# Rounding a batch's integers ahead of the previous batch's relu in three steps, and one small GpSimd block one step later

### What does this kernel compute?

```python
x = x + xattn0(layernorm(x), ctx, ctx)            # stage 1, "a_" tiles
x = x + ffn0(layernorm(x), w_up, w_down)          # stage 2, "b_" tiles: the change
x = x + causal_attention(layernorm(x), ctx, ctx)  # stage 3, "c_" tiles
x = x + workspace_ffn(layernorm(x), ...)          # stage 4, "d_" tiles

def hbitlinear(x, w):                 # used twice in ffn0
    xh = fwht(x)                      # Hadamard transform of the last dimension
    scale = 127 / max(|xh|)           # per token
    xq = clip(round(xh * scale), -127, 127) / scale
    return einsum(xq, ternary(w))     # w rounded to -s, 0, s
def ffn0(x):
    h = hbitlinear(x, w_up)           # 512 -> 1024
    h = square(relu(h))
    return hbitlinear(h, w_down)      # 1024 -> 512
```

### What does the change do?

In ScalarE's steps 2, 3 and 4 both operations of the first rounding of batch k - 1 (batches 1, 2 and 3) are issued before the relu of batch k - 2. Before, the first of them came after the squares, and the second at the beginning of the next step. All other steps keep the old order. On GpSimd the block that sets the causal stage's constant and takes the first inverse root goes from step 10 to step 11, where it follows the low sums of batch 6.

```diff
@@ gpsimd
-            if t.k == 10:
+            if t.k == 11:
                 pool.memset(after.neg_half[:, :], -0.5).then_inc(after.preset, 1)
                 pool.wait_ge(after.preset, 1)
                 after.rstd_of(pool, 0)
@@ scalar
+        def rounded(t, back):
+            b, j = t.batch(back), t.slot(back, 8)
+            act.wait_ge(mul1_chain, 3 * b + 3)
+            at_least(act, q1_chain, 2 * b)
+            act.activation(rnd1[:, :], t1_ps[:, :], ACT.Copy, scale=mul1[:, j:j + 1], bias=ROUND).then_inc(q1_chain, 1)
+
+        def quantised(t, back):
+            b, i = t.batch(back), t.slot(back, 2)
+            act.wait_ge(q1_chain, 2 * b + 1)
+            at_least(act, q1T_filled, b - 1)
+            act.activation(q1[:, i, :], rnd1[:, :], ACT.Copy, bias=-ROUND).then_inc(q1_chain, 1)
+
         def step(t):
-            if t.exists(2):
-                (the body of quantised for batch k - 2)
+            early = 2 <= t.k <= 4
+            if t.exists(2) and not 3 <= t.k <= 5:
+                quantised(t, 2)
                 yield
...
+            if early:
+                rounded(t, 1)
+                yield
+                quantised(t, 1)
+                yield
             if t.exists(2):
                 b = t.batch(2)
                 act.wait_ge(hT_filled, b + 1)
                 at_least(act, sq_chain, 3 * b)
                 act.activation(relu[:, :], hT_ps[:, :, :], ACT.Relu).then_inc(sq_chain, 1)
                 yield
...
-            if t.exists(1):
-                (the body of rounded for batch k - 1)
+            if t.exists(1) and not early:
+                rounded(t, 1)
                 yield
```

More of the change, by code:

```diff
@@ L1306, in _ @@
         act.wait_ge(ffn.w_coef_done, 2)
-        def step(t):
-            if t.exists(2):
[L1309 to L1312, removed]
+        def rounded(t, back):
[8 more added lines that the diff above has]
+            act.activation(q1[:, i, :], rnd1[:, :], ACT.Copy, bias=-ROUND).then_inc(q1_chain, 1)
+        def step(t):
+            early = 2 <= t.k <= 4
+            if t.exists(2) and not 3 <= t.k <= 5:
+                quantised(t, 2)
                 yield
```

### Where does the old version spend its time?

The page is one execution under the profiler, slowest core; times in us unless marked ns, Lnnn a source line. Parts: engine busy times, 40 slices in busy tenths (PEclk is TensorE's granted clock), DMA queues, the critical chain, the costliest instruction groups (busy, mean ns, idle before and its releaser), DMA issues. The chain is left out here.

```text
span 535.0 us, 9753 instructions; the slowest of 8 cores (528.9 to 535.1 us)
## 1 busy us (share of the span) xinstructions
PE 480.3 (90%) x3382; PEld 233.0 (44%) x3382; DVE 392.8 (73%) x667; ACT 331.1 (62%) x819; POOL 251.5 (47%) x306
## 2 busy tenths in 40 slices
PE   1888999999999999978898799999989999998994
PEld 0232222222222222338787555555553836556461
DVE  4798999888998888227797668778875557657584
ACT  3537676787777887976877558788851225243222
POOL 1986617199900674767861324646414012021252
PEclk9998999999999999998999899999999999999998
DMA  8499492739758343524001003647400000000022
GB/s 178 67 196 215 86 179 75 145 90 242 136 67 111 54 139 102 154 97 124 1 16 46 2 2 86 197 121 193 133 1 1 2 0 2 1 1 2 0 80 78
DMA packets 40697, 45.79 MB, mean 86 GB/s; under 512 B 7194, under 2 KB 27082, under 8 KB 40650
## 3 DMA queue, kind: packets, MB, share of 16 engines
q1 hardware_dynamic: 39598, 44.02, 37.1%
q10 hardware_dynamic: 1052, 1.16, 0.7%
HBM read 27.57 MB, written 6.42 MB: 64 GB/s over the span
## 5 line engine op out<-in xcount | busy, mean ns | idle before, releaser
L620 DVE TENSOR_REDUCE a_neg_max<-banks 128x2 f32<-128x1024 f32 x128 | 150.9, 1217 | 22.7 <-PE banks L797 21.9
L849 ACT ACTIVATE a_P<-banks 128x512 f32<-128x512 f32 x256 | 135.6, 609 | 46.4 <-PE banks L762 45.2
L762 PE MATMUL banks<-a_Q,a_K 98*128 98x512 bf16 x256 | 80.0, 385 | 1.6 <-ACT a_P L849 0.5
L797 PE MATMUL banks<-a_K,a_Q 96*128 96x512 bf16 x256 | 76.8, 385 | 2.4 <-DVE a_neg_max L620 2.2
L736 PE MATMUL banks<-a_P,a_V 128*32 128x512 f32 x512 | 68.2, 611 | 0.0
L762 PEld LDWEIGHTS banks<-a_Q,a_K 98*128 98x128 bf16 x256 | 20.9, 96 | 82.9 <-ACT a_P L849 50.5
L1802 ACT ACTIVATE c_P<-banks,c_bias 128x128 f32<-128x128 f32 x128 | 45.6, 374 | 2.5 <-DVE c_bias L1639 2.4
L580 POOL TENSOR_SCALAR x_res<-x_res 128x1024 f32<-128x1024 f32 x8 | 29.0, 3626 | 13.2 <-ACT x_res L879 12.8
L797 PEld LDWEIGHTS banks<-a_K,a_Q 96*128 96x128 bf16 x256 | 22.8, 99 | 27.7 <-issue 4.0
L1634 DVE TENSOR_REDUCE banks<-banks 128x4 f32<-128x512 f32 x32 | 22.2, 693 | 10.2 <-PE banks L1712 10.1
L1802 ACT ACTIVATION_READ_ACCUMULATOR c_P<-banks,c_bias 128x1 f32 x128 | 27.3, 213 | 0.0
(11 more groups left out here) (296 smaller groups left out, 1077.5 us busy)
## 6 DMA issues: line engine op xcount, KB each, us to landing
a_Q<-a_q_split SPq DMA_DIRECT2D x42, 128.0 KB, 5.6
a_K<-a_k_split SPq DMA_DIRECT2D x42, 128.0 KB, 7.1
w_first_in<-in_x_dram SPq DMA_DIRECT2D x14, 256.0 KB, 5.7
heads_out<-a_out_sb SPq DMA_DIRECT2D x13, 256.0 KB, 2.1
w_third_in<-in_ctxT_dram SPq DMA_DIRECT2D x8, 256.0 KB, 7.7
x_res<-in_w_upT_dram SPq DMA_DIRECT2D x4, 512.0 KB, 11.6
x_res<-in_w_downT_dram SPq DMA_DIRECT2D x4, 512.0 KB, 8.2
c_KD<-in_ctxT_dram SPq DMA_DIRECT2D x32, 64.0 KB, 3.2
```

Of the source, the lines that this page charges most:

```text
L620: dve.tensor_reduce(neg_max[:, p, 2 * u:2 * u + 2], max_ps[u % 2][:, :, :], AX.X, ALU.max, negate=True).then_inc(max_taken, 1)
L762: pe.matmul(ring(s, use_of(k))[:, :], K[i][:, h, n:n + 128], Q[i][:, h, :], start=True, stop=True).then_inc(scores_filled, 1)
L797: last = pe.matmul(max_ps[u % 2][:, j, :], Q[i][0:KROW, h, m:m + 128], K[i][0:KROW, h, :], start=True, stop=True)
L849: act.activation(P[p][j][:, part, :], ring(s, use_of(k))[:, :], ACT.Exp, scale=SCALE).then_inc(exp_done, 1)
```

### What were the times without the change?

| | us |
|---|---|
| median of 3 runs | 537.84 (537.27 to 537.91) |
| the profiled execution's own time | 537.24 |
| span of its slowest core | 535.0 |
| PE / DVE / ACT / POOL busy | 480.3 / 392.8 / 331.1 / 251.5 |
| ACT idle ahead of the second rounding L1318, until DVE's multiplier | 16.1 over 8 |
| DVE idle ahead of the first sums L1142, until ACT's squares | 16.3 over 8 |
| POOL idle ahead of the causal variance L1470 | 45.3 over 8 |

### Faster or slower?

The edit hardly moved the run time (+0.39%).

The changed kernel takes 539.46 us (median of 15 runs, lowest 538.41); before takes 537.91 us in the same rounds. The ratio is 1.0039, 95% interval 1.0027 to 1.0051: slower, by about 1.5 to 2.7 us. The profiled execution took 538.51 us, its slowest core 536.2 us.

The account below looks back on a forecast made before the run. No engine was taken as full; the handing of one batch between ScalarE, VectorE and TensorE bounds the kernel. +1.4 us (held relu) and -0.6 (GpSimd) sum to +0.8: 537.84 to 538.6 us, range 536.9 to 540.1.

Parts of the forecast that it names:

- step 4: ScalarE's relu waits for a multiplier moved to about 253.8 us plus 1.15 us of operations, starting at 254.95, 1.4 us late.
- GpSimd part: Low sums go ahead of the first causal variance; normalisation starts 0.7 us sooner, TensorE gains 0.6 until ScalarE's cast binds.
- Integers that are ready earlier: On VectorE they pay only where it waits for them; the batch 3 clamp had VectorE's own queue ahead.
- Step 2: Batch 1's rounding and cast, about 0.65 us each, fit ScalarE's 1.27 us idle; VectorE's 0.71 us wait goes.
- Step 3: On ScalarE the multiplier ends near 244.6 us, 1.15 us of operations follow, the relu starts near 245.8: 0.2 us won.
- +1.4 us carried to the end of the stage: Ternary stage: nothing returns the 1.4 us delay of the held relu, so all of it reaches the stage's end.
- The rival named in the prediction: TensorE's first products clock higher, relu only 0.3 us late, GpSimd brings 1.3: 536.8 us; faster by over 0.2% held at 0.2.

### Why was the prediction half right?

The main cause of the measured outcome is the early rounding in step 4 of ScalarE. With it alone added to the kernel before, the time went from 537.86 to 541.45 us (ratio 1.0067, 1.005 to 1.0083); with it alone taken out of the changed kernel, from 539.46 to 536.43 us (ratio to before 1.0039, 1.0027 to 1.0051, then 0.9986, 0.9967 to 1.0005). It costs in two ways of nearly the same size, a held relu and a fall of TensorE's clock behind it, and the small GpSimd part pays about 1.5 us of it back.

The forecast was 538.6 us, within a range of 536.9 to 540.1; measured were 539.46 us and a ratio of 1.0039 (1.0027 to 1.0051), so the time lay in the range, 0.9 us above the forecast value. No change within 0.2% was held a little likelier than slower, and slower is what came. That the number came so near is in part luck: the loss in the ternary stage was forecast as 1.4 us and came as 3.5, the gain by GpSimd as 0.6 and came as 2.1, and the two misses nearly cancel. Point by point:

- **The relu of step 4 is held for its multiplier: right, its size short.** It was said that the multiplier ends after the relu could have begun, that the rounding and cast follow it, and that the relu starts at 254.95 us on the time of before's core 3, 1.4 us late. The last output copy of the stage before starts 0.36 us sooner in the changed kernel's core 7; with these added the relu started at 255.42, 1.88 us late, and the rounding ahead of it had waited 0.53 us for VectorE's reciprocal. The missing half us has two parts. The multiplier was to end 0.25 us sooner than before and ended 0.1 us later (254.12 in place of 254.04). And the two operations took 1.3 us rather than 1.15, as the cast reads what the rounding writes: it started 0.72 us after it, where independent operations of this size followed one another after 0.52 to 0.57. Measured from the last output copy of the stage before, VectorE's sums of batch 2 started 22.9 us after it in place of 21.05: 1.85 us on the cores that set the time.
- **Integers that are ready earlier do not help where VectorE has its own queue ahead: right.** The clamp of batch 3 started 2.85 us after VectorE's first sums of batch 2, before (259.40) as after (260.90), though ScalarE's cast had come 2.9 us sooner (254.52, with 0.36 added 254.88, against 257.79). The Trainium skill, "Perfetto Trace Analysis", section "Per-instruction lifecycle: what the profiler-reported window actually captures", calls ScalarE, VectorE and GpSimd strict first-in-first-out engines; the clamp, which stays behind the sums and the multiplier with its data long there, agrees.
- **The early roundings of steps 2 and 3 cost little: right in size on the cores that set the time, wrong in the steps.** Step 2 was to fit in an idle stretch of 1.27 us. The rounding started only 0.75 us after the output copy had ended, and the first relu came 0.75 us late. Part of the 0.75 us was the issue of the copy's transfer, 0.33 us in ScalarE's own queue; what the rest was is open. Step 3 was to win 0.2 us and lost 0.1. By the sums of batch 1 the shift was 0.1 us on the four slowest cores, but only because their batch 1 product had already run slowly before (2.73 us in core 3), so that the relu had to wait for it anyway. On the two cores that had run it in 1.95 us these sums started 11.1 us after the last output copy before; with steps 2 and 3 early they start 12.8 us after it on every core, 1.7 us later, and with step 4 put back 0.5 us of that is left at the sums of batch 2. With step 4 put back and steps 2 and 3 left early the kernel took 536.43 us, against 536.32 with none of them early.
- **The step that failed: +1.4 us carried to the end of the stage, with TensorE's own speed left as it was.** The held relu makes TensorE wait longer ahead of the up product of batch 3. In before's core 3 it waited 0.42, 1.21 and 0.17 us there, with matmuls between; in the changed kernel 0.42, 1.39 and up to 1.73 us on six cores, and 0.47 and 1.7 us on the two whose batch 2 product had been slow. Behind these waits the granted clock was 0.50 (core 7, 262.3 to 264.0 us), that is 1.2 GHz in place of 2.4, and the up product of batch 3 took 3.2 to 3.6 us on six of eight cores in place of 1.95. From the sums of batch 2 to those of batch 3 VectorE took 10.49 us in place of 8.87 in the profiled core, 1.6 us more, and the delay at the sums of batch 3 was 3.5 us. With spare products in those waits the product took 1.95 us on all cores, the stretch from the last output copy of the first stage to the last multiplier of the ternary stage fell from 77.5 to 77.9 us on most cores to 75.9 on all, and the time from 539.46 to 537.97 us. The Trainium skill, "TensorE: Matmul & The Clock Gate", Part 1, says that the throttled clock is the default and activity releases it; by that rule the spare products should keep it up, and the trace agrees. That the waits let the clock fall is shown by this; whether their greater length does it alone, or also that the transposes of the integers, now earlier, no longer stand between them, no run separates.
- **The GpSimd part: the mechanism right, the size short.** Forecast were 0.6 us, until ScalarE's cast binds again. On cores whose clock stayed up the order gave 0.55 us (9.11 against 8.56 us from the sums of batch 7 to the last multiplier). But the cores that set the time had run the out product behind it at half clock, 3.07 us in place of 1.89, and with the low sums moved no core did: there it gave 2.1 us (10.71 to 8.57). The cast did not bind; the transposes came directly behind that product. Alone the part made 537.86 into 536.32 us (ratio 0.9978, 0.9955 to 1.0002), and with it taken out of the changed kernel the time was 541.08.

The terms as measured, from the slowest core of the profile before to that of the one after: +1.85 us for the held relu, +1.6 for the clock, -2.1 for GpSimd, in sum +1.35 us, where the ratio of the times says 1.5 to 2.7. The rival named in the prediction, early integers that keep TensorE busier and the first products at a higher clock, did not come: the batch 1 product kept the clock on two cores before and on two after, the batch 2 product lost it on two cores after and on none before, and the batch 3 product on six.

### What carries over to other kernels?

Where engines work in order, an operation that is moved ahead of another holds it until its own inputs are there and it is done. So compare that moment with the one at which the other could have started: in step 4 the multiplier came 0.5 us after that moment and two operations of 1.3 us followed, and the move cost over 3 us. In steps 2 and 3 the relu was held as well, and it was nearly free only because on the cores that set the time another delay, the batch 1 product at half clock, already stood there; if that delay goes, the 0.5 us of the cores without it is what the move costs. Before a wait on TensorE is lengthened, moved or joined to another, read the granted clock behind the present ones on all cores: the cost of a wait is its length and, where the clock falls, the matmuls behind it at half speed. A core that runs the same program without the fall shows what part of a change is order and what part is clock.

### What did the runs show of the hardware that was not expected?

- With one program and one order of work some cores of the chip lose the clock behind a wait and others do not. In the changed kernel six cores ran the batch 3 product in 3.2 to 3.6 us and two in 1.95. Cores 4 and 5 had the same waits ahead of it, 1.39 and 1.73 us, with the same Hadamard product of 1.16 us between. Core 4, shown first, lost the clock and ended at 536.2 us, core 5 kept it and ended at 531.3. What decides between them is open. It is not the batch 1 product alone, which had been slow on core 4 (3.10 us) and not on core 5: with the three early roundings alone one core ran batch 1 in 1.96 us and batch 3 in 3.62, another batch 1 in 3.62 and batch 3 in 1.95.

```profile
258.66 1.16 PE L1266 MATMUL banks<-w_had,b_zT 128*128 128x128 f32 x8 [1.39 <-ACT b_zT L1386]
261.54 1.01 PE L1274 MATMUL banks<-c_identb,b_q 128*128 128x128 bf16 x8 [1.73 <-DVE b_q1T L1174]
262.35 3.18 PE L1285 MATMUL banks<-b_q1T,w_up_ternary 128*128 128x128 bf16 x32
```

```profile
255.37 1.16 PE L1266 MATMUL banks<-w_had,b_zT 128*128 128x128 f32 x8 [1.39 <-ACT b_zT L1386]
258.25 0.61 PE L1274 MATMUL banks<-c_identb,b_q 128*128 128x128 bf16 x8 [1.73 <-DVE b_q1T L1174]
258.70 1.95 PE L1285 MATMUL banks<-b_q1T,w_up_ternary 128*128 128x128 bf16 x32
```

- One wait of 1.76 us (low sums first) left the out product at 1.89 us on all eight cores, in each of the five kernels with that order; two waits of 1.35 and 0.85 us with 1.13 us of matmuls between them left it at 3.07 to 3.48 us on four of eight cores before, and slow on seven and on all eight in the two other kernels with that order.
- Spare products can themselves run at half clock and then delay the real one: six took 2.77 us in place of 1.46, and with them 1.1 us of the gain was lost on three cores.
